# Four normalised tiles of a group shared among ScalarE, VectorE and GpSimd

### Which function is being tuned?

```python
h = maximum(_layernorm(x, axis=-1), 0.0)
# L0
A_norm = A + eye(n)
deg = sum(A_norm, axis=0) + sum(A_norm, axis=1) - diagonal(A_norm)
dinv = rsqrt(deg)
A_hat = A_norm * dinv[:, None] * dinv[None, :]
agg = einsum('nm,bmd->bnd', A_hat, features)      # features = h
h = relu(_batchnorm(agg.reshape(-1, d) @ W1.T + b1, g1, be1))   # W1: 256 x 128
...
```

### What does the change do?

In the first part alone, ScalarE normalises tiles 0 and 1 of each group. Tile 2 goes to VectorE and tile 3 to GpSimd, each as two operations in place: scale * x + bias, then max with 0. On VectorE they stand in turn t for group t-1, one behind each half of the `Y1` statistics, which is split for that. On GpSimd both follow the parameters of the same group. TensorE's aggregate waits for all three. The next parameters also wait for VectorE's read of the old ones.

```diff
-        def normalise(act, ph, g, par, used):
+        def normalise(act, ph, g, par, used, count=GT):
...
-            for i in range(GT):
+            for i in range(count):
...
+        def affine_tile(eng, g, par, i):
+
+            return eng.tensor_scalar(tile(st_0[:, 1, par, :], i), X[:, bass.ds((g * GT + i) * P, P)],
+                                     norm[:, 0, par, 0, i:i + 1], norm[:, 0, par, 1, i:i + 1], ALU.mult, ALU.add)
+
+        def relu_tile(eng, par, i):
+            h = tile(st_0[:, 1, par, :], i)
+            return eng.tensor_scalar(h, h, 0.0, None, ALU.max)
...
                 past(nc.gpsimd, s(ph + "_h"), g - 1)
+                if ph == "l0":
+                    past(nc.gpsimd, s("l0_dve_z"), g - 1)
...
-            each_group([(0, first_params)])
+            def pool_tile(g, par):
+                pool.wait_ge(s("l0_norm"), g + 1)
+                past(pool, s("l0_agg"), g - 1)
+                affine_tile(nc.gpsimd, g, par, GT - 1).then_inc(s("l0_pool_z"), 1)
+                pool.wait_ge(s("l0_pool_z"), g + 1)
+                relu_tile(nc.gpsimd, par, GT - 1).then_inc(s("l0_pool_h"), 1)
+
+            each_group([(0, first_params), (0, pool_tile)])
...
-                (0, lambda g, par: normalise(act, "l0", g, par, s("l0_agg"))),
+                (0, lambda g, par: normalise(act, "l0", g, par, s("l0_agg"), ACT_TILES)),
...
-            each_group([(0, first_stats), (5, two(hidden_stats))], turns=XQ)
+            def tile_affine(g, par):
+                dve.wait_ge(s("l0_norm"), g + 1)
+                past(dve, s("l0_agg"), g - 1)
+                affine_tile(nc.vector, g, par, ACT_TILES).then_inc(s("l0_dve_z"), 1)
+
+            def tile_relu(g, par):
+                dve.wait_ge(s("l0_dve_z"), g + 1)
+                relu_tile(nc.vector, par, ACT_TILES).then_inc(s("l0_dve_h"), 1)
+
+            each_group([(0, first_stats), (5, lambda g, q: hidden_stats(g, 0)), (1, two(tile_affine)),
+                        (5, lambda g, q: hidden_stats(g, 1)), (1, two(tile_relu))], turns=XQ)
...
             def l0_aggregate(g, par):
                 pe.wait_ge(s("l0_h"), g + 1)
+                pe.wait_ge(s("l0_dve_h"), g + 1)
+                pe.wait_ge(s("l0_pool_h"), g + 1)
```

More of the change, by code:

```diff
@@ L19 @@
 MASKED = -1e30
+ACT_TILES = 2
 F32 = mybir.dt.float32
@@ L532, in first_stats, with hidden_stats @@
                     normalised_graph()
-            def hidden_stats(g, par):
+            def hidden_stats(g, m):
                 dve.wait_ge(s("l0_y"), g + 1)
-                for m in range(HALVES):
-                    last = nc.vector.bn_stats(ystats[:, m, bass.ds(g, 1), :], Y1[:, m, bass.ds(g * GC, GC)])
-                last.then_inc(s("l0_hst"), 1)
-            each_group([(0, first_stats), (5, two(hidden_stats))], turns=XQ)
+                nc.vector.bn_stats(ystats[:, m, bass.ds(g, 1), :], Y1[:, m, bass.ds(g * GC, GC)]).then_inc(s("l0_hst"), 1)
+            def tile_affine(g, par):
[7 more added lines that the diff above has]
+                        (5, lambda g, q: hidden_stats(g, 1)), (1, two(tile_relu))], turns=XQ)
             def batch_norm(k, gamma, beta, name):
@@ L552, in batch_norm_end @@
                 return nc.vector.tensor_tensor(bn[:, k, 5:6], vecs[:, beta:beta + 1], bn[:, k, 6:7], ALU.subtract)
-            dve.wait_ge(s("l0_hst"), NG)
+            dve.wait_ge(s("l0_hst"), HALVES * NG)
             for m in range(HALVES):
```

### What did one profiled run look like?

The page is one execution under the profiler, slowest core; times in us unless marked ns, Lnnn a source line. Parts: engine busy times, 40 slices in busy tenths (PEclk is TensorE's granted clock), DMA queues, the critical chain, the costliest instruction groups (busy, mean ns, idle before and its releaser), DMA issues.

```text
span 628.6 us, 9598 instructions
## 1 busy us (share of the span) xinstructions
PE 561.3 (89%) x2970; PEld 440.6 (70%) x2970; DVE 449.1 (71%) x1172; ACT 441.5 (70%) x922; POOL 199.1 (32%) x339
## 2 busy tenths in 40 slices
PE   3999596799988988989999999998399999999995
PEld 2544233588876767878878889786277888888874
DVE  4674676699757777777777787776438777777674
ACT  4999484799957667666666666665168878787764
POOL 4552000544470000000000000000548778787663
PEclk9999798799999999989999999999689999999999
DMA  7300000000300000000000000000000000000001
GB/s 240 101 2 1 1 1 0 1 1 2 134 2 1 0 2 1 1 0 2 0 1 1 1 2 0 1 0 2 0 1 0 19 18 35 19 35 18 35 35 67
DMA packets 5696, 12.21 MB, mean 19 GB/s; under 512 B 1040, under 2 KB 1296, under 8 KB 5520
## 3 DMA queue, kind: packets, MB, share of 16 engines
q1 hardware_dynamic: 4752, 10.49, 4.7%
q10 hardware_dynamic: 896, 1.14, 0.6%
HBM read 7.43 MB, written 4.19 MB: 18 GB/s over the span
## 4 chain that ended last, share of the span: by engine, by line
PE 39%; DVE 26%; ACT 15%; issue 10%; POOL 7%; DMA 1%; DVEq 0%; POOLq 0%; ACTq 0%
PE PS L753 15%; DVE gates L681 6%; ACT gates L465 6%; PE PS L795 5%; PE PS L760 4%; ACT st L281 3%; DVE cell L678 3%; ACT Y L403 3%; DVE ig L673 3%; PE PS L850 3%; DVE cell L675 3%; PE PS L859 2%; DVE h_hi L683 2%; POOL norm L308 2%; PE PS L823 2%
## 5 line engine op out<-in xcount | busy, mean ns | idle before, releaser
L461 ACT ACTIVATE gates<-PS,gate_bias 128x512 f32<-128x512 f32 (+1 forms) x230 | 138.2, 667 | 9.5 <-PE PS L859 6.6
L351 POOL TENSOR_TENSOR late<-h_hi,h_lo 128x512 f32<-128x512 f32 x16 | 20.4, 1280 | 259.1 <-DVE h_lo L685 259.1
L850 PE MATMUL PS<-h_hi,w_hi 128*128 128x512 f32 (+1 forms) x230 | 89.6, 390 | 8.2 <-ACT gates L461 5.7
L850 PE MATMUL PS<-h_lo,w_hi 128*128 128x512 f32 (+1 forms) x230 | 88.6, 385 | 0.0
L850 PE MATMUL PS<-h_hi,w_lo 128*128 128x512 f32 (+1 forms) x230 | 88.5, 385 | 0.0
L681 DVE TENSOR_TENSOR gates<-gates 128x512 f32<-128x512 f32 (+1 forms) x66 | 44.5, 674 | 49.7 <-ACT gates L465 49.7
L465 ACT ACTIVATE gates<-cell 128x512 f32<-128x512 f32 (+1 forms) x50 | 30.6, 612 | 64.0 <-DVE cell L678 48.2
L308 POOL TENSOR_TENSOR norm<-var_eps,half_neg 128x4 f32<-128x4 f32 x64 | 66.2, 1034 | 21.9 <-ACT st L281 14.6
L753 PE MATMUL PS<-mats,late 128*128 128x128 f32 x512 | 68.0, 279 | 1.1 <-ACT late L397 1.1
L753 PEld LDWEIGHTS PS<-mats,late 128*128 128x128 f32 x512 | 63.6, 194 | 6.9 <-issue 3.6
L397 ACT COPY late<-PS 128x512 f32<-128x512 f32 x80 | 45.5, 575 | 31.0 <-PE PS L760 27.3
(11 more groups left out here) (129 smaller groups left out, 1135.0 us busy)
## 6 DMA issues: line engine op xcount, KB each, us to landing
X<-in_x SPq DMA_DIRECT2D x16, 256.0 KB, 4.0
out<-X SPq DMA_DIRECT2D x16, 256.0 KB, 2.0
raw_w<-in_lstm SPq DMA_DIRECT2D x1, 2048.0 KB, 8.2
mats<-in_mats ACTq DMA_DIRECT2D x1, 768.0 KB, 8.8
rows<-in_rows ACTq DMA_DIRECT2D x1, 192.0 KB, 6.7
mats<-in_mats ACTq DMA_DIRECT2D x1, 64.0 KB, 3.3
A<-in_adj ACTq DMA_DIRECT2D x2, 16.0 KB, 3.8
AT<-in_adjt ACTq DMA_DIRECT2D x2, 16.0 KB, 3.8
```

Source lines behind the costliest of these rows:

```text
L461: nc.scalar.activation(gates[:, par, gate, 0:w], bank(gate, n, p), func, bias=gate_bias[:, col:col + 1]).then_inc(s(name + "_done"), 1)
L850: last = mm(bank(gate, n, p), wt[:, p - 1, gate, :], windows((h_hi, h_lo)[part], p, j, half, u), start=k == 0, stop=k == 2 and j == 0)
```

### What were the times without the change?

| what | value |
|---|---|
| measured, median of 3 | 632.01 us |
| profiled execution, its own time | 630.43 us |
| its span | 628.6 us |
| first part, to the end of the last statistics of `Y1` | 0 to 65.8 us |
| 40 to 60 us: busy PE, DVE, ACT, POOL | 18.27, 11.22, 20.00, 7.67 us |
| GpSimd for the parameters of one group (5.26 to 7.16 us) | 1.90 us |
| VectorE in one group: Y1 statistics, token statistics, their aggregation | 1.29, 0.85, 0.36 us |
| ScalarE in one group: four tiles, copy, two halves of `Y1` | 1.37, 0.45, 1.34 us |
| last aggregate (8 records) from 58.57, last two hidden (8 records) | 1.16, 3.45 us |
| GpSimd memset of 128x128 | 0.205 us |

### Did it help?

The kernel now needs 0.59% more time.

The changed kernel takes 634.65 us, the median of 12 runs (632.65 to 635.89), beside 630.19 us for the kernel before (12 runs, 628.52 to 632.22). The ratio is 1.0059 with a 95% interval of 1.0041 to 1.0076, so the change costs 0.6%, about 3.7 us (the two medians lie 4.46 us apart; among executions with the same mean granted clock, 0.969, they are 633.21 and 629.83 us, 3.4 us apart). The profiled execution has a span of 634.1 us at 0.966.

A forecast was written before the change was run, and what follows sets the result against it. ScalarE bounds the first part at 3.17 us a group; the group falls to about 2.9 us, limited by TensorE and VectorE. Saving 3.9 us less 1.5 us at the start nets 2.4 us: 629.7 us, range 626.8 to 632.8 us.

The forecast's parts named there:

- ScalarE bounded the loop: First part before the change: ScalarE's normalise sets the group at 3.17 us, and TensorE waits 0.29 us of it.
- its own work would fall to about 2.5 us: ScalarE in the first part: two of four tiles leave, half of 1.37 us, from 3.17 to 2.48 us a group.
- GpSimd would need 2.6 to 2.7 us a group: GpSimd in the first part: 1.90 us of parameters plus two tile operations of 0.3 to 0.4 us each.
- VectorE would be near the limit with 2.95 to 3.1 us: VectorE in the first part: 2.50 us a group plus two operations of at most 0.29 us each.
- TensorE would need 2.75 to 2.88 us: TensorE in the first part: 3.17 less 0.29 us a group, perhaps 2.75 us when its pipeline doesn't drain.
- the loop would fall to 2.9 us and save 3.9 us: First part: group limited by TensorE and VectorE together, 0.26 us saved in each of 15 steps between first and last aggregate.
- the start would cost 1.4 to 1.5 us: Group 0: GpSimd's tile delays the graph's power by 0.7 us, VectorE's tile the first aggregate by another 0.7 us.
- the drain would stay as it was: Behind the last aggregate: two hidden products, `Y1` and its statistics stay unchanged, as does everything behind the barrier.
- The named way to a slower kernel: First part: VectorE and GpSimd slow each other or wait on semaphores, group stays 3.2 us; slower by over 0.2%, chance 0.16.

### Why was the prediction wrong?

The forecast was 629.7 us, faster by 2.4 us than the 632.01 us then at hand; the change made the kernel slower by about 3.7 us (ratio 1.0059, 1.0041 to 1.0076). The change normalises two tiles of each group of four on ScalarE, one on VectorE and one on GpSimd. The main cause of the loss is that GpSimd, which makes the parameters and now a tile too, became the engine that bounds the first part. Its turn takes 3.34 us a group, back to back from group 2 to group 15, where ScalarE had needed 3.17 us. A second cause is the later start, 1.70 of the 2.47 us by which the first part ends later; but the forecast had the start at 1.5 us, and it missed by the loop. From the first aggregate to the last it forecast 3.9 us less, and the kernel took 0.6 us more. With nothing taken away but GpSimd's second operation on its tile, its turn fell to 2.70 us, the loop to 2.61 us, and the kernel took 625.06 us instead of the 630.46 us of the kernel before. With GpSimd's tile given back to ScalarE, and VectorE's kept, the loop took 2.79 us and the kernel 626.44 us.

- **That ScalarE bounded the loop, and that its own work would fall to about 2.5 us: right.** It was busy 20.00 us of 20 before and 15.02 us after, which is 15.02 / 20 x 3.34 = 2.51 us a group, and waited up to 0.8 us a group for GpSimd's parameters. Taking work off it pays when it lands elsewhere: with three tiles on ScalarE and one on VectorE the first part ended at 61.78 us instead of 65.80.
- **That GpSimd would need 2.6 to 2.7 us a group, and so stay out of the way: wrong, and this is the step that failed.** It was the sum of 1.90 us of parameters and two operations estimated at 0.3 to 0.4 us each (which adds up to 2.5 to 2.7 us). The size came from a memset of the same 128x128 tile, 0.205 us, which reads nothing. The two arithmetic operations took 0.52 and 0.54 us, with gaps 1.22 us. And the 1.90 us ran from the first operation's start to the last one's end; from the first operation to the tile's start it is 2.12 us, since the power starts 0.17 us behind what it waits for, not 0.07 us, and 0.11 us lie ahead of the tile. 2.12 + 1.22 = 3.34 us, which is 0.64 to 0.74 us above the estimate and 0.17 us above the old limit.
- **That VectorE would be near the limit with 2.95 to 3.1 us: too high.** With its tile in place and GpSimd's max left out, its turn kept up with GpSimd's 2.70 us, while it was busy 10.00 of 10 us in 30 to 40 us. From the start of each of its two tile operations to the next start it is 45.64 - 45.38 = 0.26 us and 46.37 - 46.25 = 0.12 us, not 0.29 us each: the spans of neighbouring operations overlap.
- **That TensorE would need 2.75 to 2.88 us: too high.** With GpSimd's max left out it ran without idle time at 2.61 us a group. The 2.88 us were the old group less its idle time of 0.29 us; the aggregate, 1.16 us there, takes 0.89 us where TensorE does not stop ahead of it.
- **That the loop would fall to 2.9 us and save 3.9 us from the first aggregate to the last: wrong.** This stretch went from 58.57 - 11.30 = 47.27 us to 61.06 - 13.19 = 47.87 us. It grew by only 0.6 us, though 13 turns that are 0.17 us longer make 2.2 us, because the kernel before had lost time of its own early in its loop: its ScalarE began the tiles of group 2 at 14.38 and those of group 3 at 18.89 us, 4.51 us apart, and only then took 3.17 us a group. GpSimd's turns of 3.34 us ran from group 2 on.
- **That the start would cost 1.4 to 1.5 us: right in both mechanisms, a little small.** GpSimd's tile of group 0 held up the power for the graph by 10.31 - 9.16 = 1.15 us (0.7 us forecast), and VectorE's tile of group 0 stood behind the graph, 13.19 - 11.30 = 1.89 us in all. With only these two moved, the first aggregate was back at 11.30 us and the first part ended 1.70 us earlier, at 66.57 us. So of the 2.47 us by which the first part ends later, 1.70 us are the start and 0.77 us the rest, the loop. The start is the larger item in this subtraction, but it is not what decides the sign: the kernel with the start repaired was still slower than the one before (633.27 us, ratio 1.0036, 1.0017 to 1.0056), and the one with GpSimd's tile removed was faster in spite of a first aggregate at 12.05 us.
- **That the drain would stay as it was: right,** 7.21 against 7.23 us.
- **The named way to a slower kernel,** VectorE and GpSimd slowing each other, for about 634 us: a minor part. That its time lies close to the measured 634.65 us is luck, as the loop was long for another reason. Without VectorE's tile, GpSimd's first operation on its tile took 0.46 instead of 0.52 us and the group 3.25 instead of 3.34 us, still above 3.17 us. The Trainium skill, GPSIMD Engine Reference, section 1, says that GpSimd shares its SBUF interfaces with VectorE, with contention for VectorE instructions in a 2-port mode or with two SBUF inputs. The 0.06 us would fit such sharing, but GpSimd's max took 0.54 us with VectorE's max running beside it and without, so the runs do not show what the 0.06 us are.

The measured loss is about 3.7 us by the ratio, with an interval of roughly 2.6 to 4.8 us, and the end of the first part shows 2.47 us of it. The rest, about 1.2 us, stays open; the programs are the same from there on. In the profiled executions the product behind the batch norm took 31.84 us against 30.78 us before. That follows the clock granted to TensorE at its start, which returned from its lower level, 1.2 GHz, to 2.4 GHz about 6.0 us into this product in the changed kernel and 3.9 us in the kernel before (from, to, length, busy times, granted clock; two lines of before, then two of after):

```profile
72.00:75.00 3.00, 3.00 (x5) 1.29 (x4) 1.32 (x8) 0.54 (x2) 0.00 (x0) 0.53 0.00 0
75.00:78.00 3.00, 3.00 (x8) 1.06 (x6) 1.85 (x3) 2.69 (x4) 0.00 (x0) 1.00 0.00 0
75.00:78.00 3.00, 3.00 (x5) 1.17 (x4) 1.30 (x5) 0.77 (x2) 0.00 (x0) 0.50 0.00 0
78.00:81.00 3.00, 3.00 (x7) 1.27 (x6) 0.89 (x2) 1.64 (x4) 0.00 (x0) 0.77 0.00 0
```

The clock fell while TensorE stood idle for 5.7 us ahead of this product, at the barrier. All six kernels fit: with a mean granted clock of 0.70, 0.72, 0.79, 0.79, 0.81 and 0.85 in its first 10 us the product took 31.84, 31.64, 31.00, 30.97, 30.78 and 30.38 us. In the changed kernel this 1.06 us was mostly won back behind the product, where 6.8 us instead of 13.7 us up to 121 us passed at the lower clock: at a like point of both programs, 131.43 us and 128.62 us, the two are 2.81 us apart. So this does not account for the 1.2 us, and no run here does.

### What carries over to other kernels?

Before work is moved off the limiting engine, write down the whole turn of the engine that receives it, from one start of its first instruction to the next, gaps between dependent operations included, and compare that with the old limit; the busy time of a chain of short operations understates that turn. In the loop before, GpSimd was busy 10.30 of 20 us, and its parameters held it 1.90 us of each 3.17 us; after, it was busy 16.36 of 20 us, 82%, and had no room left. The price of an operation is taken from a row with the same kind of operation, not from a memset of the same size. The Trainium skill, Perfetto Trace Analysis, section Identifying the Most-Contended Engine, goes by highest occupancy and judges TensorE by other measures than its matmul busy time; this trace agrees, with ScalarE at 20.00 us of 20 before and GpSimd at 16.36 us, ahead of VectorE's 15.18 and ScalarE's 15.02, after. Finally, look at turn 0 apart from the loop: a small operation put ahead of a one-time chain (here 1.15 us on a power of one column) delays everything behind it.

### What did the runs show of the hardware?

- On GpSimd a tensor_scalar over 128x4 took 0.20 or 0.23 us and one over 128x128 took 0.52 or 0.54 us, where VectorE's took 0.35 and 0.21 us for the same two tile operations. A memset of the same tile on GpSimd took 0.205 us. The Trainium skill, GPSIMD Engine Reference, section 8, puts VectorE at about twice the speed for elementwise work; here GpSimd's max took 0.54 / 0.21 = 2.6 times as long, its scale and bias 0.52 / 0.35 = 1.5 times.
- The same two operations cost VectorE's queue 0.38 us and GpSimd's 1.22 us. In the loop of the changed kernel GpSimd's records do not overlap, and a gap of 0.07 to 0.17 us follows each. Five of the six operations of a turn wait for the one before them; the first of a turn needs only VectorE's statistics, and a gap of 0.08 us stands ahead of it all the same.
- TensorE's granted clock was 0.50, its lower level of 1.2 GHz, at the start of the product behind the barrier in all six kernels, after 5.7 us without a matmul. The time that passed before it came back differed between executions (3.1 to 6.0 us into the product), and with it the time of the product, 30.38 to 31.84 us.
- TensorE ran this loop at 2.61 us a group at a granted clock of 1.00, the full 2.4 GHz, once its producers kept up: 0.89 us for the aggregate's eight records, 1.72 us for the hidden product's four.
